# DLRM tower: another order for fills, Gram units and layer 1, and a last round written out by hand

## The chip, the cores and the metric

The kernel runs on 1 core of one Trainium2 chip. The metric is the device time of an execution in microseconds (us). Its engines are called PE (TensorE: matrix products and transposes), ACT (ScalarE), DVE (VectorE), POOL (GpSimd, which issues the gathers) and SP (SyncE, which issues most other transfers). They run side by side, each through its own instructions in order, and wait for each other by semaphores.

## The reference

For each of 2048 samples, 26 embedding rows of 128 values are looked up in 26 tables, and together with a dense row they are multiplied with each other in pairs; the products and the dense row go through three dense layers.

```python
e = jnp.stack([tbl_0[ids[:, 0]], ..., tbl_25[ids[:, 25]]], axis=1)      # 2048 x 26 x 128
sd = jnp.einsum('bfd,bd->bf', e, dense)
ss = jnp.einsum('bfd,bgd->bfg', e, e)
pairs = ss[:, iu, ju]                                                   # 325 pairs f < g
h = jnp.concatenate([dense, sd, pairs, dense], axis=1)
h = jnp.maximum(h @ W_top1 + b_top1, 0.0)                               # 607 -> 512
h = jnp.maximum(h @ W_top2 + b_top2, 0.0)                               # 512 -> 256
y = h @ W_top3                                                          # 256 -> 1
```

## The kernel before, in words

The samples are worked on in 8 rounds (`PAIRS`) of 256. In round i the vectors of the 27 features of each sample are brought, feature dimension on the partitions, into `vecs`, and then every sample's 27 x 27 products are made.

*Where the vectors come from.* Sixteen tables are gathered row by row: POOL (`gather`, line 333) issues 4 indirect DMAs of 128 rows per chunk into one of 9 row buffers, 8 chunks to a round. PE turns each chunk by 4 transposes into the one PSUM bank `turn_ps` (`turn`, line 719), and ACT copies it into `vecs` (`turn`, line 401). Such a pair is called a fill here; there are 8 in a round, and PE's next fill waits (`turned_moved`) until ACT has copied the one before. Ten small tables are held on the chip, split in an upper and a lower part (fp32r), and looked up for 512 samples at a time: DVE builds a one-hot of 4 blocks (`build_onehot`, line 530, two buffers), PE multiplies it with both parts, 8 matmuls to a half (`look_up`, line 706), and ACT takes the result (`take`, line 372), the half of the first round directly to `vecs` or by way of `staged`. From `staged`, `place_first` and `place_second` (lines 384 and 389) copy several tables at once into `vecs` when a round begins. `place_dense` (line 396) copies the dense row. The look-ups for the next 512 samples are spread over two rounds: three tables in the front part (`tables_ahead`) and two between the Gram units (`tables_between`). Rounds 6 and 7 have fewer: the front part of round 6 holds the last three, and between its Gram units and in round 7 there are none.

*Gram units.* `gram(i, u, half)` (line 728) multiplies the 27 vectors of each of 32 samples with themselves. `vecs[:, s, :]` is both operands, 27 columns wide. A round has 4 units of 2 halves. The trace shows 64 pairs of a weight load and a matmul for the 32 samples of a half, since an fp32 matmul appears there as two. The units alternate between two banks `gram_ps`. Unit 0 waits for the placed tables (`chip_placed`), the dense row and the first 4 fills, unit 2 for the other 4 fills. DVE copies each unit to `products` (`move_gram`, line 545).

*From products to the layers.* SP writes the products of a round to DRAM (`write_products`) and reads them back in 12 transfers (`read_dots`) so that each pair becomes a partition of `dots`. ACT's and DVE's `split` (lines 407 and 564) make an upper and a lower fp32r part. Layer 1 of round i-1 is done in round i in 4 chunks of 12 matmuls (`layer1`, line 748); `relu1` (ACT) and `lower_h1` (DVE) take it out. Layer 2 (`layer2`, line 766, two halves of 12 matmuls) and layer 3 (`layer3`, line 777) of round i-2 are done in round i, with `relu2` on ACT and `mix` and `move_y` on DVE.

*The order.* All of it is written out by hand in each engine's program: PE's from line 797 on, ACT's in `second_half_of_512` (odd rounds, line 442), `first_half_of_512` (even rounds, line 471) and the loop at line 490, DVE's at line 624. `LAST` is 7. PE's round 7 stands apart: layer 2 of round 5, fills 0 to 3, `layer3`, units 0 and 1, fills 4 and 5, half of layer 1 of round 6, fill 6, the other half, fill 7, units 2 and 3. Behind it comes the tail: layers 2 and 3 of round 6 and all layers of round 7, with the products written and read in two parts, and 12 matmuls (`IDLE_MATMULS`, line 915) whose result nothing reads.

## Time and profile before

| what | us |
|---|---|
| median of 3 runs (lowest to highest) | 391.06 (390.47 to 394.71) |
| the profiled execution's own time | 392.72 |
| its span, first to last instruction | 390.8 |
| PE busy, 5636 matmuls | 342.6 |
| POOL busy | 254.4 |
| DVE busy | 243.3 |
| ACT busy | 174.6 |
| mean granted TensorE clock | 0.943 of full speed |

An engine's busy time counts the time in which at least one of its instructions ran, not the time between them; the device time is set by the chain of waits through the engines. The profile's chain that ended last is 68% PE. All profile rows come from the one profiled execution and count from its span's start.

### The profile page before, as it was taken

How to read it: one execution, taken by the hardware profiler on the slowest of the kernel's cores; microseconds unless marked ns; L12 is line 12 of the kernel's file. 1: busy time of each engine (PE TensorE's matmuls, PEld its weight loads, DVE VectorE, ACT ScalarE, POOL GpSimd, SP SyncE). 2: the span in 40 equal slices, each digit the busy share in tenths (PEclk: the TensorE clock that was granted, in tenths of full speed). 3: DMA queues.
4: the chain of work that ended last, by engine and by line, in shares of the span. 5: the costliest groups of instructions: out<-in, count | busy, mean ns of one | idle time of the engine just before them, and what ended most of it. 6: DMA issues, size and time to landing. Idle time of an engine off the chain costs nothing.

```text
span 390.8 us, 12538 instructions
## 1 busy us (share of the span) xinstructions
PE 342.6 (88%) x5636; PEld 277.2 (71%) x5636; DVE 243.3 (62%) x196; ACT 174.6 (45%) x217; POOL 254.4 (65%) x270
## 2 busy tenths in 40 slices
PE   3999998959899989998999989898999887458695
PEld 1666666746787878777978878787878777348595
DVE  4999999668918972887559764796389321102222
ACT  3445545045640684068423853466317743713211
POOL 6777777777777777777777777777777776002100
PEclk9999999978999999999999999999999996655789
DMA  7998112355323664365426752565336424101020
GB/s 200 255 242 288 47 50 53 83 169 144 90 84 84 192 99 118 83 192 88 129 57 191 123 123 57 170 144 99 81 111 173 71 57 140 38 3 54 13 66 0
DMA packets 33252, 43.58 MB, mean 112 GB/s; under 512 B 20457, under 2 KB 22212, under 8 KB 33200
## 3 DMA queue, kind: packets, MB, share of 16 engines
q1 hardware_dynamic: 24017, 25.82, 24.1%
q0 software_dynamic: 8416, 16.88, 19.3%
q8 instruction: 44, 0.72, 0.8%
q10 hardware_dynamic: 767, 0.09, 0.2%
q14 instruction: 8, 0.07, 0.1%
HBM read 35.67 MB, written 7.09 MB: 109 GB/s over the span
## 4 chain that ended last, share of the span: by engine, by line
PE 68%; issue 13%; ACT 8%; DVE 7%; DMA 2%; ACTq 1%; SPq 0%; DVEq 0%
PE look_ps L715 31%; PE mlp_ps L760 11%; PE gram_ps L741 10%; PE turn_ps L725 8%; DVE onehot L542 6%; ACT vecs L366 5%; PE mlp_ps L774 4%; PE mlp_ps L702 2%; ACTq L510 1%; DMA table_raw<-in_tbl 1%; DMA bounce<-products 1%; ACT w_hi L366 1%; PE look_ps L880 0%; ACT staged L366 0%; DVE w_lo L603 0%
## 5 line engine op out<-in xcount | busy, mean ns | idle before, releaser
L341 POOL DMA_INDIRECT rows<-in_tbl,ids_sb x256 | 249.6, 975 | 79.1 <-issue 77.1
L542 DVE TENSOR_TENSOR onehot<-ids_wide,row_ps 125x2048 fp32r<-125x2048 int32 x60 | 136.5, 2284 | 17.5 <-PE look_ps L715 17.5
L715 PE MATMUL look_ps<-onehot,table_hi 125*128 125x512 f32 x320 | 134.8, 421 | 9.9 <-DVE onehot L542 5.6
L715 PE MATMUL look_ps<-onehot,table_lo 125*128 125x512 f32 x320 | 127.8, 399 | 0.0
L366 ACT ACTIVATE vecs<-turn_ps 128x512 f32<-128x512 f32 x64 | 78.0, 1218 | 78.5 <-PE turn_ps L725 78.2
L715 PEld LDWEIGHTS look_ps<-onehot,table_hi 125*128 125x128 f32 x320 | 61.5, 192 | 29.6 <-issue 8.4
L715 PEld LDWEIGHTS look_ps<-onehot,table_lo 125*128 125x128 f32 x320 | 61.6, 192 | 11.1
L741 PEld LDWEIGHTS gram_ps<-vecs 128*27 128x27 f32 x4096 | 44.9, 108 | 30.5 <-issue 22.4
L741 PE MATMUL gram_ps<-vecs 128*27 128x27 f32 x4096 | 54.2, 196 | 13.9 <-issue 9.5
L553 DVE COPY products<-gram_ps 128x432 f32<-128x432 f32 x32 | 19.3, 606 | 61.8 <-PE gram_ps L741 61.7
L725 PE MATMUL turn_ps<-ident,rows 128*128 128x128 f32 x256 | 42.4, 291 | 13.5 <-ACT vecs L366 13.5
L366 ACT ACTIVATE vecs<-staged 128x1280 f32<-128x1280 f32 (+2 forms) x15 | 31.9, 2125 | 40.7 <-issue 40.7
L725 PEld LDWEIGHTS turn_ps<-ident,rows 128*128 128x128 f32 x256 | 31.3, 147 | 25.1 <-ACT vecs L366 16.0
L542 DVE TENSOR_TENSOR onehot<-mlp_ps,row_id 125x2048 fp32r<-125x2048 f32 x20 | 44.9, 2288 | 0.7 <-PE look_ps L715 0.7
L366 ACT ACTIVATE vecs<-look_ps 128x256 f32<-128x256 f32 x25 | 18.2, 728 | 54.2 <-PE gram_ps L741 31.2
L760 PE MATMUL mlp_ps<-dots_hi,w_hi 128*128 128x256 f32 x112 | 21.1, 313 | 2.3 <-ACT dots_hi L366 2.3
L361 POOL DMA_DIRECT2D dots<-bounce x7 | 4.1, 608 | 28.9 <-DMA bounce<-products 28.9
L366 ACT ACTIVATE staged<-look_ps 128x256 f32<-128x256 f32 (+1 forms) x40 | 20.5, 519 | 2.2 <-PE look_ps L715 1.9
L568 DVE TENSOR_TENSOR dots_lo<-dots,dots_hi 128x256 fp32r<-128x256 f32 x7 | 3.0, 425 | 25.6 <-ACT dots_hi L366 25.6
L760 PE MATMUL mlp_ps<-dots_hi,w_lo 128*128 128x256 f32 x112 | 18.3, 288 | 0.0
L760 PE MATMUL mlp_ps<-dots_lo,w_hi 128*128 128x256 f32 x112 | 18.3, 288 | 0.0
L760 PEld LDWEIGHTS mlp_ps<-dots_hi,w_hi 128*128 128x128 f32 x112 | 15.8, 199 | 3.1 <-issue 2.7
(75 smaller groups left out, 246.5 us busy)
## 6 DMA issues: line engine op xcount, KB each, us to landing
ids_wide<-in_ids_t SPq DMA_DIRECT2D x30, 256.0 KB
bounce<-products SPq DMA_DIRECT2D x7, 864.0 KB, 3.8
table_raw<-in_tbl SPq DMA_DIRECT2D x10, 448.0 KB
rows<-in_tbl,ids_sb POOLq DMA_INDIRECT x256
dots<-bounce SPq DMA_DIRECT2D x84, 26.0 KB
dots<-in_dense_t SPq DMA_DIRECT2D x8, 128.0 KB
w_raw<-in_w_rows SPq DMA_DIRECT2D x4, 256.0 KB, 17.8
bounce<-products SPq DMA_DIRECT2D x2, 432.0 KB, 2.4
```

Of the source, the lines that this page charges most:

```text
L341: nc.gpsimd.indirect_dma_start(out=rows[:, buffer, at, :], out_offset=None, in_=table[gathered[g]], in_offset=bass.IndirectOffsetOnAxis(ap ...
L361: pool.dma_start(to, source).then_inc(last_by_pool_landed, DMA)
L366: return nc.scalar.activation(out_ap, in_ap, ACT.Copy)
L510: act.dma_start(to, source).then_inc(last_dots_landed[k], DMA)
L542: nc.vector.tensor_tensor(onehot[:, n % ONEHOTS], ids.unsqueeze(1).to_broadcast([TP, MH, WIDE]), rows_at.unsqueeze(2).to_broadcast([TP, MH ...
L553: nc.vector.tensor_copy(to[:, :, at:at + GROUPS_PER_UNIT], gram_ps[n % 2][:, :, 0:V].rearrange("p g v -> p v g")).then_inc(gram_moved, 1)
L702: nc.tensor.matmul(mlp_ps[x % 2][0:TP].rearrange("p a s -> p (a s)"), ident[0:X, x:x + 1].to_broadcast([X, TP]), ids_first_f, start=True, ...
L715: last = nc.tensor.matmul(look_ps[x % 2][:], part[:, x, m, :], onehot[:, n % ONEHOTS, m % MH, :], start=(m == 0 and part is table_hi), sto ...
L725: last = nc.tensor.transpose(turn_ps[:, at, :], rows[:, c % ROW_BUFFERS, at, :], ident[:])
L741: last = nc.tensor.matmul(gram_ps[n % 2][j * QUAD:j * QUAD + V, g, 0:V], vecs[:, s, :], vecs[:, s, :], start=True, stop=True)
L760: last = nc.tensor.matmul(mlp_ps[c // 2][:, c % 2, :], w[:, k, c * P:(c + 1) * P], d[:, k, :], start=((w, d, k) == terms[0]), stop=((w, d, ...
L774: last = nc.tensor.matmul(mlp_ps[m][:, 0, :], w[:, c, m * P:(m + 1) * P], h[:, c, :], start=(t == 0 and c == 0), stop=(t == 2 and c == C1 ...
```

## The change

In rounds 1 to 6 each of PE's fills 0 to 4 moves by a place or so: fill 0 stands in front of the first look-up, fill 1 in front of that of the second table, fill 2 in front of that of the third, fill 3 between its two halves, and fill 4 behind the first chunk of layer 1 and the first Gram half; fills 5 and 6 each move behind one more Gram half. ACT's program follows: fill 0 before `relu2`, the `split` behind fill 3, and in even rounds the second `relu2` behind the placing copy. In round 6, where no look-ups stand between Gram units, layer 2 of round 5 does. In round 7 layer 2 is gone from the front, Gram halves alternate with fills and chunks of layer 1, and all of layer 1 of round 6 with both `relu1` comes before fill 7. The copy of the first five staged tables in round 7 goes from ACT to DVE, in one operation with a semaphore of its own. Neither kernel has an unread matmul in rounds 1 to 7, and the 12 of the tail stay.

```diff
--- before.py
+++ after.py
@@ -153,6 +153,7 @@
         looked_up = sem("looked_up")
         looked_moved = sem("looked_moved")
         chip_placed = sem("chip_placed")
+        chip_placed_by_dve = sem("chip_placed_by_dve")
         turned = sem("turned")
         turned_moved = sem("turned_moved")
         gram_ready = sem("gram_ready")
@@ -447,10 +448,10 @@
                 if to_come < DOUBLES:
                     take(to_come, 0)
                     take(to_come, 1)
+                turn(i, 0)
                 if i >= 2:
                     relu2(i - 2, 0)
                 place_second(d, (2, 3, 4))
-                turn(i, 0)
                 for x in tables[0:1]:
                     take(to_come, x)
                 if i >= 2:
@@ -461,47 +462,57 @@
                     take(to_come, x)
                 place_dense(i)
                 turn(i, 2)
-                if i < LAST:
-                    split(i - 1)
                 turn(i, 3)
+                split(i - 1)
                 for x in tables[2:3]:
                     take(to_come, x)
-                turn(i, 4)
+
+            def last_round():
+                act.wait_ge(gram_ready, LAST * UNITS)
+                turn(LAST, 0)
+                for m in range(C2):
+                    relu2(LAST - 2, m)
+                turn(LAST, 1)
+                place_second(LAST // 2, (5, 6, 7, 8, 9))
+                turn(LAST, 2)
+                place_dense(LAST)
+                turn(LAST, 3)
+                turn(LAST, 4)
+                split(LAST - 1)
+                turn(LAST, 5)
+                turn(LAST, 6)
+                relu1(LAST - 1, 0)
+                relu1(LAST - 1, 1)
+                turn(LAST, 7)
 
             def first_half_of_512(i):
                 d, tables = tables_ahead(i)
                 act.wait_ge(gram_ready, i * UNITS)
                 take(d, 5)
+                turn(i, 0)
                 relu2(i - 2, 0)
-                turn(i, 0)
                 take(d, 6)
-                relu2(i - 2, 1)
                 place_first(d)
                 take(d, tables[0])
+                relu2(i - 2, 1)
                 turn(i, 1)
                 place_dense(i)
                 take(d, tables[1])
                 turn(i, 2)
+                turn(i, 3)
                 split(i - 1)
-                turn(i, 3)
                 take(d, tables[2])
-                turn(i, 4)
-
-            for i in range(1, PAIRS):
+
+            for i in range(1, LAST):
                 if i % 2:
                     second_half_of_512(i)
                 else:
                     first_half_of_512(i)
-                turn(i, 5)
-                if i == LAST:
-                    split(i - 1)
-                turn(i, 6)
-                if i < LAST:
-                    turn(i, 7)
+                for t in range(4, FILLS):
+                    turn(i, t)
                 relu1(i - 1, 0)
                 relu1(i - 1, 1)
-                if i == LAST:
-                    turn(i, 7)
+            last_round()
             copy(dots_hi[:, KT - 1], dots[:, KT - LAST % 2]).then_inc(last_hi, 1)
             act.wait_ge(split_lo, LAST)
             act.wait_ge(last_written[1], DMA)
@@ -630,6 +641,10 @@
                     build_onehot(d, x, 1)
                     if i == 1:
                         split_w1(2, 1)
+                if i == LAST:
+                    dve.wait_ge(gram_ready, LAST * UNITS)
+                    nc.vector.tensor_copy(vecs[:, :, G + 1:G + 1 + EARLY].rearrange("d s x -> d x s"),
+                                          staged[:, 1:2 * EARLY:2]).then_inc(chip_placed_by_dve, 1)
                 if i >= 2:
                     mix(i - 2)
                 for x in tables[2:3]:
@@ -728,7 +743,9 @@
             def gram(i, u, half):
                 n = i * UNITS + u
                 if u == 0 and half == 0:
-                    pe.wait_ge(chip_placed, (i + 1) * X)
+                    pe.wait_ge(chip_placed, (i + 1) * X - (EARLY if i == LAST else 0))
+                    if i == LAST:
+                        pe.wait_ge(chip_placed_by_dve, 1)
                     pe.wait_ge(dense_placed, i + 1)
                 if u % (UNITS // TILES) == 0 and half == 0:
                     pe.wait_ge(turned_moved, i * FILLS + (u // (UNITS // TILES) + 1) * CHUNKS)
@@ -812,29 +829,29 @@
                 d, (a, b, c) = tables_ahead(i)
                 if i >= 2:
                     layer2(i - 2, 0)
+                turn(i, 0)
                 look_up(d, a, 0)
-                turn(i, 0)
                 look_up(d, a, 1)
                 if i >= 2:
                     layer2(i - 2, 1)
+                turn(i, 1)
                 look_up(d, b, 0)
-                turn(i, 1)
                 look_up(d, b, 1)
                 if i >= 2:
                     layer3(i - 2)
+                turn(i, 2)
                 look_up(d, c, 0)
-                turn(i, 2)
+                turn(i, 3)
                 look_up(d, c, 1)
-                turn(i, 3)
-                turn(i, 4)
                 layer1(i - 1, 0)
                 gram(i, 0, 0)
-                turn(i, 5)
+                turn(i, 4)
                 layer1(i - 1, 1)
                 gram(i, 0, 1)
+                turn(i, 5)
                 layer1(i - 1, 2)
+                gram(i, 1, 0)
                 turn(i, 6)
-                gram(i, 1, 0)
                 layer1(i - 1, 3)
                 turn(i, 7)
                 gram(i, 1, 1)
@@ -843,30 +860,32 @@
                     for half in (0, 1):
                         for x in tables[u - 2:u - 1]:
                             look_up(d, x, half)
+                        if not tables and half:
+                            layer2(i - 1, u - 2)
                         gram(i, u, half)
 
 
-            layer2(LAST - 2, 0)
             turn(LAST, 0)
-            layer2(LAST - 2, 1)
             turn(LAST, 1)
+            layer3(LAST - 2)
             turn(LAST, 2)
             turn(LAST, 3)
-            layer3(LAST - 2)
-            for u in (0, 1):
-                gram(LAST, u, 0)
-                gram(LAST, u, 1)
+            gram(LAST, 0, 0)
             turn(LAST, 4)
+            gram(LAST, 0, 1)
+            layer1(LAST - 1, 0)
+            gram(LAST, 1, 0)
             turn(LAST, 5)
-            layer1(LAST - 1, 0)
             layer1(LAST - 1, 1)
+            gram(LAST, 1, 1)
             turn(LAST, 6)
             layer1(LAST - 1, 2)
             layer1(LAST - 1, 3)
             turn(LAST, 7)
-            for u in (2, 3):
-                gram(LAST, u, 0)
-                gram(LAST, u, 1)
+            gram(LAST, 2, 0)
+            gram(LAST, 2, 1)
+            gram(LAST, 3, 0)
+            gram(LAST, 3, 1)
 
             def last_layer2(i, upper, lower, ready):
```

## Rows read from the trace of the kernel before

**Rows 1.** Windows: us; busy PE, PEld, DVE, ACT, POOL; PEclk; DMA; GB/s.

```profile
127.00:168.00 41.00, 39.64 (x705) 32.95 (x704) 28.72 (x23) 20.06 (x27) 30.93 (x34) 1.00 0.52 119
326.00:370.00 44.00, 27.97 (x624) 25.72 (x625) 6.01 (x12) 18.10 (x19) 7.40 (x11) 0.62 0.18 51
```

**Rows 2.** Timeline of GpSimd: start us, us, what, idle before.

```profile
329.25 0.94 POOL L341 DMA_INDIRECT rows<-in_tbl,ids_sb  x1 [0.30 <-issue]
```

**Rows 3.** Waits of PE, 99:326 us: total us, times, longest.

```profile
PE turn_ps L725 <- ACT vecs L366: 7.6, 6, 1.3
PE look_ps L715 <- ACT staged L366: 1.8, 2, 1.0
```

**Rows 4.** Timeline of PE in round 6.

```profile
306.63 0.60 PE L725 MATMUL turn_ps<-ident,rows 128*128 128x128 f32 x4
308.50 0.66 PE L725 MATMUL turn_ps<-ident,rows 128*128 128x128 f32 x4 [1.26 <-ACT vecs L366]
...
309.92 0.62 PE L760 MATMUL mlp_ps<-dots_lo,w_hi 128*128 128x256 f32 x4
```

**Rows 5.** Timeline of ACT in round 6.

```profile
305.63 1.19 ACT L366 ACTIVATE dots_hi<-dots 128x256 fp32r<-128x256 f32 x2
307.27 1.17 ACT L366 ACTIVATE vecs<-turn_ps 128x512 f32<-128x512 f32 x1 [0.45 <-PE turn_ps L725]
```

**Rows 6.** Timeline of DVE in round 6.

```profile
302.34 2.29 DVE L542 TENSOR_TENSOR onehot<-ids_wide,row_ps 125x2048 fp32r<-125x2048 int32 x1
306.85 0.42 DVE L568 TENSOR_TENSOR dots_lo<-dots,dots_hi 128x256 fp32r<-128x256 f32 x1 [2.22 <-ACT dots_hi L366]
307.19 0.95 DVE L569 TENSOR_TENSOR dots_lo<-dots,dots_hi 128x768 fp32r<-128x768 f32 x1
...
320.59 1.28 DVE L560 SCALAR_TENSOR_TENSOR dots_lo<-mlp_ps,dots_hi 128x512 fp32r<-128x512 f32 x2
```

**Rows 7.** Timeline of PE, end of round 6.

```profile
320.09 1.73 PE L741 MATMUL gram_ps<-vecs 128*27 128x27 f32 x125 [0.38 <-ACT vecs L366]
322.87 1.82 PE L741 MATMUL gram_ps<-vecs 128*27 128x27 f32 x128 [1.05 <-issue]
326.32 0.29 PE L741 MATMUL gram_ps<-vecs 128*27 128x27 f32 x3 [1.64 <-issue]
```

**Rows 8.** DMA queues, 320:327 us: packets, MB, share of the engines.

```profile
q8 instruction: 2, 0.03, 1.7%
```

**Rows 9.** Timeline of ACT, last round.

```profile
334.31 2.77 ACT L366 ACTIVATE vecs<-staged 128x1280 f32<-128x1280 f32 x1
...
362.64 1.08 ACT L418 ACTIVATE onehot<-mlp_ps 128x512 fp32r<-128x512 f32 x2 [1.52 <-PE mlp_ps L760]
```

**Rows 10.** Timeline of PE, last round.

```profile
341.24 2.96 PE L741 MATMUL gram_ps<-vecs 128*27 128x27 f32 x205 [0.82 <-ACT vecs L366]
347.09 0.85 PE L741 MATMUL gram_ps<-vecs 128*27 128x27 f32 x51 [2.90 <-issue]
...
353.67 1.19 PE L760 MATMUL mlp_ps<-dots_hi,w_hi 128*128 128x256 f32 x4 [2.30 <-ACT dots_hi L366]
...
356.37 1.05 PE L760 MATMUL mlp_ps<-dots_hi,w_hi 128*128 128x256 f32 x4
...
359.61 0.72 PE L760 MATMUL mlp_ps<-dots_hi,w_hi 128*128 128x256 f32 x4
...
364.84 1.35 PE L741 MATMUL gram_ps<-vecs 128*27 128x27 f32 x138 [1.80 <-ACT vecs L366]
368.15 1.61 PE L741 MATMUL gram_ps<-vecs 128*27 128x27 f32 x118 [1.95 <-issue]
```

**Rows 11.** Timeline of SyncE's queue, last round.

```profile
327.29 0.32 SPq L273 DMA_DIRECT2D bounce<-products  x1
332.77 6.22 SPq L282 DMA_DIRECT2D dots<-bounce  x15
```

**Rows 12.** Windows, around 83 us.

```profile
83.20:89.90 6.70, 4.51 (x13) 3.63 (x14) 3.43 (x3) 3.92 (x4) 5.09 (x6) 0.50 0.73 223
```

## The prediction

> **What bounds the kernel now.** I read the views in this order: the windows table by stage, the waits, the timeline of one steady round, then the last round. The windows [rows 1] show two regimes. In a steady round TensorE (PE) is busy 39.64 of 41 us at a granted clock of 1.00 (2.4 GHz); between 326 and 370 us, the last round, it is busy 27.97 of 44 us at 0.62, so mostly at the 1.2 GHz level; the tail, 370 to 391, is a chain through DRAM that no order of the last round shortens. So the steady rounds are bound by PE and by the few waits that interrupt it; the last round by handshakes between PE and ScalarE (ACT). GpSimd's gathers are no bound: one costs 0.94 us busy and 0.30 of issue, without a break, and the last of 256 ends at 330.2 [rows 2], while the fill that needs it stands behind the layer 1 matmuls of 359.61 [rows 10]. They have 29 us to spare.
>
> In rounds 1 to 6 PE's one repeated wait is `turn` on ACT: 7.6 us in 6 waits of at most 1.3 [rows 3]. Round 6 shows it: fill 3 at 306.63, 1.26 us idle, fill 4 at 308.50 [rows 4], since one PSUM bank serves all fills and ACT's copy of fill 3 runs from 307.27 to 308.44 [rows 5].
>
> **Part 1, the six steady rounds.** Fill 3 now stands between the two look-ups of table c, fill 4 behind layer 1's first chunk and a Gram half. The 1.26 us goes, and something else is late next: layer 1. It needs ACT's split (2 activations, 1.19 us [rows 5]) and, from its ninth matmul, VectorE's (DVE) lower part, which takes 307.19 + 0.95 - 306.85 = 1.29 us [rows 6]. In the kernel before both are done before layer 1, right behind fill 4. Now ACT does the split behind fill 3. The second look-up of c is held by its one-hot (302.34 to 304.63 [rows 6]) and keeps its time, 304.7 to 306.55. Fill 3 leaves PE at about 304.9; ACT copies it to 306.1, splits to 307.1. Layer 1 starts at 307.15 (0.6 us idle), does 8 matmuls (the row of 4 at 309.92 gives 0.115 us each, 0.93 us), waits for DVE until 307.1 + 1.35 = 308.45 (0.4 us idle), ends at 309.0. Fill 4 adds 0.36: 309.36 against 310.5 before. That is 1.1 us a round, 6.6 us for six. Behind ACT's split stands only the copy of table c (0.95 us), whose vecs half Gram unit 0 needs at about 309; it is there at 307.9. The odd rounds also let fill 0 run where a look-up waited for ACT's `staged` copy (1.8 us in 2 waits [rows 3]): 0.36 us each, mostly swallowed by the one-hots behind it; I take 0.4 in all. `relu2` of the upper half is done later in even rounds, behind the placing copy; DVE's `mix` has two one-hots in front of it and should hide that, else one one-hot is late by up to 0.5 us. From fill 4 on each fill is followed by at least a layer 1 chunk (1.4 us) before the next; a fill with ACT's copy takes 0.6 + 1.2 us, so at most 0.1 us shows. Part 1: 7.0 us; bounds: 1 (all of the wait reappears at layer 1) and 8.5 (7.6 and some 0.9 of the other waits).
>
> **Part 2, the end of round 6.** Gram units 2 and 3 have nothing between them: 125 matmul pairs, 1.05 us of "issue", 128 pairs, 1.64 us of "issue", 3 pairs [rows 7]. In that window the instruction queue moved 2 packets, 0.03 MB [rows 8], one per stop. So I read a block as about 128 load-and-matmul pairs, and the time from one resumption to the next, 326.32 - 322.87 = 3.45 us, as the fastest pace of blocks; Gram pairs use a block up in 1.4 to 1.8 us. The Trainium skill says, in "Runtime: NRT & Kernel Launch", section Instruction fetch mechanics, that blocks of 256 instructions are prefetched and that this is hidden because instructions issue more slowly than blocks arrive. The block size agrees with these rows, the hiding doesn't: by that sentence the gaps would have another cause and would stay, which is rival 4.
>
> The change puts layer 2 of round 5 here, 12 pairs a half, 1.4 us at full clock by layer 1's 0.115. Its first half needs both `relu1` and both `lower_h1`, done at 320.59 + 1.28 = 321.87 [rows 6] (they don't move against fill 7). In times of the old trace: Gram half at 320.1 to 320.8, 1.2 us idle, layer 2 to 323.4, two Gram halves to 324.8, layer 2 to 326.2, and the last half, with about 0.8 us of block wait left, to 327.4. Before, this point was 326.6; so 0.8 us is lost here and both halves of layer 2 are done, which before stood at the head of the last round, at the low clock.
>
> **Part 3, the last round**, still in old times. Before, ACT copies placed tables, `relu2` and fill 0 in that order; PE stood for a placing copy of 2.77 us [rows 9]; the first four Gram halves ran 341.24 to 347.94 with a stop of 2.90 us, layer 1 waited for ACT's split (2.30 us) and took 2.70 us a chunk until 359.6, then about 1.4 [rows 10]. Now:
> ACT copies fill 0 at 328.0 to 329.2, `relu2` twice to 329.8, fill 1 at 330.0, the five late tables 330.9 to 333.5, fill 2 to 334.6, dense to 335.2. DVE places the first five tables meanwhile. The trace has no such copy: nearest are two DVE operations of 128x512 in 1.28 us [rows 6], by elements 1.6 us for 128x1280, and ACT's own copy of that shape, 2.77 [rows 9]. I take 1.6; at 2.77 it still ends near 330.2, far ahead of Gram unit 0, so it costs 0 (bounds 0 and 0.5, `mix` and `layer3` behind it). It slows gathers at most, which have 30 us.
> PE: fill 3 at 334.7, moved by 336.8; Gram half to 337.5; fill 4, moved by 339.5; Gram half.
> ACT's split then needs the products of round 6 back from DRAM. The write starts at 327.29, the 15 transfers issued after it run from 332.77 for 6.22 us to 338.99 [rows 11]; they land about 1 us later. With part 2's shift they land at 340.8 against ACT free at 339.5: the split starts at 340.8, hi is ready at 342.0. This wait is hidden today (layer 1 starts 14 us later, at 353.67).
> Layer 1 chunk 0 from 342.0, at the low clock after this thin stretch, 2.7 us as at 353.67: 344.7; Gram half (205 pairs in 2.96 us [rows 10], so 0.9): 345.6; fill 5 and chunk 1. If the clock rises here as it did at 359.6 after 6 us of layer 1 (before: 353.67 on), about 348, the rest goes at 0.115: chunk 1 and a Gram half to 349, fill 6, chunks 2 and 3 to 352.5; `relu1` twice (1.08 us [rows 9]) and fill 7 (1.2): 354.9; the last four Gram halves 4.9 us as before (364.84 to 369.76, with a stop of 1.95 us [rows 10]): 359.8, say 360.0. Bounds: 358 with the clock up one chunk earlier, 363 if it stays low.
> Before: 369.76. Part 2 and 3 together: 9.8 us (bounds 5 and 13).
>
> **Part 4, the tail.** 21.0 us from the last Gram to the end, by DMA write, reads, layer 1, layer 2. Its order is not changed, nor are its 12 unread matmuls. Cost 0; bounds -1 and +2.5, for a clock that stands differently.
>
> **Sum.** Own time of the profiled execution 392.72 us, its span 390.8 and 1.9 around. 7.0 + 9.8 + 0 = 16.8 us less: span 374.0, own time 375.9. The median of the three runs, 391.06, is 1.66 below the profiled one, so the forecast is 391.06 - 16.8 = 374.3 us.
>
> **Rivals.** 1: the clock stays low through the last round. PE's front part is now almost transposes. For: it was 0.62 on average with more work in it. Against: the first four layer 1 chunks raised it before. Layer 1 and Gram cost 3 us more: 377.5 us. The Trainium skill ("TensorE: Matmul & The Clock Gate", Part 4: PE-mode transpose) says transposes do not count as work for the clock as matmuls do; the rows here cannot separate this from a thin stretch, and by it the first fills of the round would certainly run low.
> 2: the wait moves instead of going: layer 1 waits as long in the steady rounds as fill 4 did. For: the split now begins only behind fill 3's copy. Against: the 0.6 + 0.4 us worked out. Part 1 gives 1: 380.3 us.
> 3: slower. Layer 1's new waits in each steady round drop the clock. Before, it stood at half from 83.2 to 89.9 us [rows 12], 6.7 us, behind round 0's Gram units with their stops, and fell again behind the stops of [rows 7]. Such a fall costs up to 3.4 us. Once in each of six rounds is 20.4 us: 391.06 - 16.8 + 20.4 = 394.7 us. It decides from five such falls on. Against: 1.26 us idle in each round never made it fall.
> 4: the "issue" stops have another cause and stay (2.69 us in round 6, 2.90 in the last): 1.9 us of the first and 2.9 of the second are in my sum, so 379.1 us.
>
> **How the numbers follow.** Forecast 0.55 (own range 371 to 377), rival 1 0.15, rival 2 0.12, rival 3 0.04, rival 4 0.06, and 0.08 for a faster clock in the last round and less loss at layer 1, near 369. Range: 369.0 to 382.0, which holds all but about 0.13 (rivals 1 and 2 together 383.5, 3, and below 369). A run tells about 1%, 3.9 us, from no change: under 387 us is faster. Faster 0.93 (rival 3 and a margin left out), within 1% 0.03, slower 0.04.
>
> **What would show it.** Right: no `turn` wait of about 1.26 us in steady rounds, but layer 1 waits on `dots_hi` and `dots_lo` of 0.3 to 0.7 us; steady rounds 1.1 us shorter; the last gather still at about 329; layer 2 of round 5 between Gram halves at full clock, with one idle of about 1.2 us; in the last round ACT's split ended by DMA, then 9.8 us less from fill 7 of round 6 to the last Gram. Wrong: steady rounds of the old length (rival 2), new dips of the clock (rival 3), "issue" stops between spaced Gram halves (rival 4), a tail that differs from 21 us by over 2.

## The result and the profile after

The changed kernel takes 377.42 us (median of 4 runs, 376.90 to 377.92) against 391.69 us for the kernel before (390.47 to 394.71, now 4 runs). The ratio is 0.9624, 95% interval 0.9566 to 0.9683: 14.3 us less. The forecast was 374.3, in a range of 369 to 382. The profiled execution has an own time of 377.92 us and a span of 376.1. An execution more than 1.5% above the fastest of its kernel is left out of the ratios; below this concerns one of w12_warm and one of v2_split_pad.

The trace is cut at two places that both kernels have: PE's fill 7 of round 6, and the start of the last Gram matmul.

| stretch of the profiled execution | before, us | after, us | less |
|---|---|---|---|
| start to fill 7 of round 6 | 318.2 | 312.8 | 5.4 |
| from there to the last Gram matmul | 51.3 | 41.7 | 9.6 |
| from there to the end of the span | 21.3 | 21.6 | -0.3 |

The middle stretch, in the same way: from fill 7 of round 6 to the last Gram matmul of that round 8.2 us before and 9.5 after, from there to fill 3 of the last round 12.3 and 7.6, from fill 3 to fill 7 23.8 and 17.2, and from fill 7 to the last Gram matmul 7.1 and 7.4.

The waits of PE after, 99 to 318 us (total us, times, longest), answer to [rows 3]:

```profile
PE mlp_ps L777 <- ACT dots_hi L367: 2.6, 5, 0.5
PE gram_ps L758 <- issue: 1.5, 2, 0.8
PE mlp_ps L791 <- DVE dots_lo L571: 1.2, 1, 1.2
PE look_ps L730 <- ACT staged L367: 0.8, 2, 0.4
```

The wait of `turn` on ACT is gone from the list, and with fill 0 in the gap a look-up waits 0.8 us for `staged` where it was 1.8. In its place layer 1 (line 777) waits for ACT's `dots_hi`, 2.6 us in 5 waits where `turn` had 7.6 in 6, and Gram has a wait that no engine ends ("issue"), 1.5 us. PE's timeline of round 6 after, beside [rows 4]:

```profile
299.67 0.60 PE L740 MATMUL turn_ps<-ident,rows 128*128 128x128 f32 x4
...
302.61 0.71 PE L777 MATMUL mlp_ps<-dots_hi,w_hi 128*128 128x256 f32 x4 [0.48 <-ACT dots_hi L367]
...
303.84 0.73 PE L777 MATMUL mlp_ps<-dots_lo,w_hi 128*128 128x256 f32 x4
...
305.32 0.66 PE L740 MATMUL turn_ps<-ident,rows 128*128 128x128 f32 x4
```

Fill 3 now stands in front of the second look-up of table c, layer 1 starts 0.48 us late, and its lower part starts at 303.84 where 303.16 and four times 0.115 would give 303.6. ACT's timeline has the split behind the copy of fill 3:

```profile
300.31 1.23 ACT L367 ACTIVATE vecs<-turn_ps 128x512 f32<-128x512 f32 x1 [1.16 <-PE turn_ps L740]
301.27 1.19 ACT L367 ACTIVATE dots_hi<-dots 128x256 fp32r<-128x256 f32 x2
```

The end of round 6 and the last round on PE, beside [rows 7, 10]:

```profile
316.66 0.71 PE L791 MATMUL mlp_ps<-dots_hi,w_hi 128*128 128x256 f32 x4 [1.17 <-DVE dots_lo L571]
...
318.21 2.04 PE L758 MATMUL gram_ps<-vecs 128*27 128x27 f32 x128
320.17 0.74 PE L791 MATMUL mlp_ps<-dots_hi,w_hi 128*128 128x256 f32 x4
...
324.43 0.66 PE L740 MATMUL turn_ps<-ident,rows 128*128 128x128 f32 x4 [1.36 <-ACT vecs L367]
...
329.91 1.12 PE L740 MATMUL turn_ps<-ident,rows 128*128 128x128 f32 x4 [2.67 <-ACT vecs L367]
332.49 0.97 PE L758 MATMUL gram_ps<-vecs 128*27 128x27 f32 x64 [1.47 <-ACT vecs L367]
...
337.14 1.20 PE L777 MATMUL mlp_ps<-dots_hi,w_hi 128*128 128x256 f32 x4 [1.74 <-ACT dots_hi L367]
...
341.56 0.72 PE L777 MATMUL mlp_ps<-dots_hi,w_hi 128*128 128x256 f32 x4
...
349.55 1.37 PE L758 MATMUL gram_ps<-vecs 128*27 128x27 f32 x138 [1.81 <-ACT vecs L367]
353.12 1.61 PE L758 MATMUL gram_ps<-vecs 128*27 128x27 f32 x118 [2.20 <-issue]
```

Layer 2 of round 5 (line 791) waits 1.17 us for DVE and runs at full clock; 128 Gram pairs in 2.04 us stand where there were two stops of 1.05 and 1.64 us. Layer 1's first chunk starts at 337.14 instead of 353.67. At 341.56 its matmuls are fast again. The last 256 pairs still have their stop, 2.20 us. On DVE, ACT and SyncE's queue:

```profile
323.60 1.69 DVE L646 COPY vecs<-staged 128x1280 f32<-128x1280 f32 x1
```

```profile
326.08 2.77 ACT L367 ACTIVATE vecs<-staged 128x1280 f32<-128x1280 f32 x1
...
334.54 1.19 ACT L367 ACTIVATE vecs<-turn_ps 128x512 f32<-128x512 f32 x1 [2.31 <-PE turn_ps L740]
335.85 1.15 ACT L367 ACTIVATE dots_hi<-dots 128x256 fp32r<-128x256 f32 x2
```

```profile
323.71 0.32 SPq L274 DMA_DIRECT2D bounce<-products  x1
328.35 6.23 SPq L283 DMA_DIRECT2D dots<-bounce  x15
```

DVE's placing copy takes 1.69 us. ACT's split starts at 335.85, 0.12 us behind the end of its copy of fill 4 (334.54 + 1.19). The reads of the products are issued until 334.58, and the last of them landed at 335.82, by the updates of its semaphore in the trace: so it was DMA that held the split, for 0.1 us. In a second trace of the same kernel (after_again) it held it for 0.36 us:

```profile
337.29 1.15 ACT L367 ACTIVATE dots_hi<-dots 128x256 fp32r<-128x256 f32 x2 [0.36 <-DMA dots<-bounce]
```

### The profile page after: what moved, and what is told of

The parts are those of the page before. It is cut to its first block, busy times and chain, and to the rows that moved or that the text cites. A ratio compares the mean times of both kernels' runs of the same rounds, so it can differ in the third digit from the quotient of the medians.

```text
span 376.1 us, 12536 instructions
## 1 busy us (share of the span) xinstructions
PE 337.7 (90%) x5636; PEld 271.4 (72%) x5636; DVE 244.1 (65%) x197; ACT 171.2 (46%) x215; POOL 257.4 (68%) x270
## 4 chain that ended last, share of the span: by engine, by line
PE 66%; issue 13%; DVE 8%; ACT 6%; DMA 3%; SPq 2%; ACTq 1%; DVEq 0%
PE look_ps L730 30%; PE gram_ps L758 10%; PE mlp_ps L777 10%; PE turn_ps L740 7%; DVE onehot L553 4%; PE mlp_ps L791 4%; PE mlp_ps L717 2%; ACT dots_hi L367 2%; DMA bounce<-products 2%; ACT vecs L367 2%; DVE dots_lo L580 2%; SPq L283 1%; ACTq L521 1%; DMA table_raw<-in_tbl 1%; DVE w_lo L614 1%
## 5 line engine op out<-in xcount | busy, mean ns | idle before, releaser
L342 POOL DMA_INDIRECT rows<-in_tbl,ids_sb x256 | 252.6, 987 | 79.0 <-issue 76.5
L367 ACT ACTIVATE vecs<-staged 128x1280 f32<-128x1280 f32 (+2 forms) x13 | 29.1, 2241 | 34.1 <-issue 34.1
L367 ACT ACTIVATE vecs<-look_ps 128x256 f32<-128x256 f32 x25 | 17.3, 694 | 58.5 <-PE gram_ps L758 31.0
L740 PEld LDWEIGHTS turn_ps<-ident,rows 128*128 128x128 f32 x256 | 29.4, 146 | 12.7 <-issue 5.3
L777 PEld LDWEIGHTS mlp_ps<-dots_lo,w_hi 128*128 128x128 f32 x112 | 15.3, 193 | 1.6 <-DVE dots_lo L580 1.6
```

The lines of the kernel that those rows point to most:

```text
L342: nc.gpsimd.indirect_dma_start(out=rows[:, buffer, at, :], out_offset=None, in_=table[gathered[g]], in_offset=bass.IndirectOffsetOnAxis(ap ...
L367: return nc.scalar.activation(out_ap, in_ap, ACT.Copy)
L740: last = nc.tensor.transpose(turn_ps[:, at, :], rows[:, c % ROW_BUFFERS, at, :], ident[:])
L777: last = nc.tensor.matmul(mlp_ps[c // 2][:, c % 2, :], w[:, k, c * P:(c + 1) * P], d[:, k, :], start=((w, d, k) == terms[0]), stop=((w, d, ...
```

## The experiments

Each ratio below is against runs of the kernel before on the same chip, whose medians lie between 391.3 and 391.7 us. What tells more is the same cut of each profiled execution:

| kernel | time, us | to fill 7 of round 6 | to the last Gram | to the end |
|---|---|---|---|---|
| before | 391.69 | 318.2 | 51.3 | 21.3 |
| after | 377.42 | 312.8 | 41.7 | 21.6 |
| after_again | 377.38 | 313.2 | 42.3 | 20.8 |
| s1_steady_only | 386.06 | 313.3 | 49.9 | 20.8 |
| s2_last_only | 382.95 | 318.5 | 42.0 | 20.9 |
| s3_layer2_back | 379.59 | 315.3 | 42.3 | 20.4 |
| s4_place_on_act | 384.38 (one run) | 317.4 | 44.3 | 20.8 |
| g1_units_together | 383.74 (one run) | 318.0 | 43.6 | 20.3 |
| p5_pad | 377.17 (one run) | 314.0 | 39.1 | 22.3 |
| p5_timed | 377.05 | 314.9 | 37.5 | 20.9 |
| p12_pad | 378.03 | 314.7 | 40.4 | 20.3 |
| v1_split_early | 376.12 | 313.1 | 41.5 | 21.0 |
| v2_split_pad | 372.80 | 312.1 | 38.9 | 21.1 |

(w12_warm is not in the table; its section says why.)

**Are there two separate gains?** s1_steady_only takes the changed order for rounds 1 to 6 and leaves layer 2 of round 5 and round 7 as before (first diff, against the changed kernel); s2_last_only does the opposite (second diff, PE's part for rounds 1 to 6).

```diff
-                        if not tables and half:
-                            layer2(i - 1, u - 2)
...
+            layer2(LAST - 2, 0)
             turn(LAST, 0)
+            layer2(LAST - 2, 1)
             turn(LAST, 1)
...
```

```diff
                 turn(i, 2)
-                look_up(d, c, 0)
+                look_up(d, c, 1)
                 turn(i, 3)
-                look_up(d, c, 1)
+                turn(i, 4)
                 layer1(i - 1, 0)
                 gram(i, 0, 0)
-                turn(i, 4)
...
```

> The changed order in rounds 1 to 6 alone; layer 2 of round 5 and the whole last round stand as in the kernel before. Theory (two separate gains that add up): 5.4 us less than the kernel before, as fill 7 of round 6 came 5.4 us earlier in the changed kernel: 386 us, the stretch from that fill to the last Gram matmul 51 to 52 us as before. Rival (the gain of the last round needs the denser rounds, or the other way round): less than 3 or more than 8 us.

> The changed last round, with layer 2 of round 5 between Gram halves of round 6 and the copy on DVE; rounds 1 to 6 otherwise as before. Theory: 9.6 us less than the kernel before: 382 us, with six waits of about 1.26 us of fill 4 still there. Rival (not additive): under 7 or over 12 us less.

s1 takes 386.06 us, ratio 0.9877 (0.9826 to 0.9928), 5.3 us less than before; s2 takes 382.95, ratio 0.9794 (0.9744 to 0.9844), 8.4 us less. Together 13.7, against 14.3 for both at once. In s1 the stretch to fill 7 of round 6 is short and the next one nearly as before; in s2 it is the other way round. The waits of PE in s2, 99 to 318 us, are those of the kernel before:

```profile
PE turn_ps L743 <- ACT vecs L367: 7.6, 6, 1.3
```

The two gains add up within what 4 runs tell (the intervals are 4 us wide); the first theory holds.

**What layer 2's move is worth.**

```diff
-                        if not tables and half:
-                            layer2(i - 1, u - 2)
...
+            layer2(LAST - 2, 0)
             turn(LAST, 0)
+            layer2(LAST - 2, 1)
             turn(LAST, 1)
             layer3(LAST - 2)
```

> The changed kernel with layer 2 of round 5 back at the head of the last round, in front of fills 0 and 1. Theory (layer 2 matters since it fills a stretch where PE would stop for instruction blocks, and since it is out of ACT's chain at the head of the last round): the end of round 6 is 1.0 us shorter at fill 7 to last Gram (stops of 1 and 1.6 us come back in place of layer 2), the last round 4 to 5 us longer, in all 3 to 4 us slower than the changed kernel: 381 us. Rival (the last round is bound by the products of round 6 coming back from DRAM, so layer 2 is hidden at its head): within 1 us of the changed kernel.

379.59 us, ratio 0.972 (0.9661 to 0.978), 2.2 us slower than the changed kernel with intervals that overlap. In the traces the stretch to the last Gram is 0.6 us longer than in the changed kernel's and as long as in after_again's; most of the slower time, 2.5 us, stands in rounds 1 to 6, whose program is the same. PE's timeline shows the stops back, and layer 2 at the low clock:

```profile
319.98 1.78 PE L758 MATMUL gram_ps<-vecs 128*27 128x27 f32 x128 [0.96 <-issue]
323.71 0.24 PE L758 MATMUL gram_ps<-vecs 128*27 128x27 f32 x3 [1.95 <-issue]
323.88 1.22 PE L791 MATMUL mlp_ps<-dots_hi,w_hi 128*128 128x256 f32 x4
```

From the last Gram matmul of round 6 to fill 3 it takes 10.7 us instead of 7.6, 3.1 more, where 4 to 5 were expected. But the end of round 6 is 1.0 us shorter, from fill 3 to fill 7 it is 0.8 shorter and from there 0.6, since the clock fell and rose at other moments. So the move gains 3 us at the head and gives 2.4 back. In the traces that is the rival's number, within 1 us, though not for its reason; that the move pays on the whole isn't shown.

**The copy on DVE.**

```diff
                 relu2(LAST - 2, m)
+                place_second(LAST // 2, (0, 1, 2, 3, 4))
                 turn(LAST, 1)
...
-                if i == LAST:
-                    dve.wait_ge(gram_ready, LAST * UNITS)
-                    nc.vector.tensor_copy(vecs[:, :, G + 1:G + 1 + EARLY].rearrange("d s x -> d x s"),
```

> The changed kernel with the copy of the five early tables back on ACT, behind relu2 and in front of fill 1. Theory (ACT is the chain at the head of the last round): ACT's 2.5 us come in full: fill 3 and the split 2.5 us later, 380 us. Rival (the split waits for the products from DRAM, which ACT's idle time covers): fill 4 is 2.5 us later but the split less, under 1.5 us in all.

One execution, 384.38 us, of which 4.6 us were lost before the edit, in rounds 1 to 6. From fill 7 of round 6 to the last Gram it takes 44.3 us, 2.6 more than the changed kernel and 2.0 more than after_again. ACT's timeline has both placing copies on its chain:

```profile
330.04 2.73 ACT L366 ACTIVATE vecs<-staged 128x1280 f32<-128x1280 f32 x1
...
333.55 2.76 ACT L366 ACTIVATE vecs<-staged 128x1280 f32<-128x1280 f32 x1
```

Counted from the last Gram matmul of round 6, fill 3 comes 2.2 us later than in the changed kernel and layer 1 1.9 us later; 0.6 us of the 2.6 were lost before that, where the program is the same. So nearly all of the 2.5 us comes, about 2 us, as far as one execution can tell.

**Are the "issue" stops block borders?** g1_units_together puts the four halves of units 0 and 1 of the last round together; the padding kernels put 5 or 12 matmuls, whose result nothing reads, behind fill 7 (second diff, p5_pad; p12_pad has range(12)).

```diff
             turn(LAST, 3)
             gram(LAST, 0, 0)
+            gram(LAST, 0, 1)
+            gram(LAST, 1, 0)
+            gram(LAST, 1, 1)
             turn(LAST, 4)
-            gram(LAST, 0, 1)
             layer1(LAST - 1, 0)
-            gram(LAST, 1, 0)
...
```

```diff
             turn(LAST, 7)
+            for _ in range(5):
+                nc.tensor.matmul(look_ps[0][:, 0:NS], w2_hi[:, 0, 0:P], w2_hi[:, 0, :], start=True, stop=True)
             gram(LAST, 2, 0)
```

> The changed kernel, but the four halves of Gram units 0 and 1 of the last round stand together behind fill 3, with fills 4 to 6 and layer 1 behind them. Theory (a block of instructions is 128 pairs and blocks come at best each 3.4 us): a stop of PE marked issue of 1 to 2.5 us inside these 256 pairs, and the last Gram 1 to 3 us later. Rival (the stops come from something else and the spacing is of no use): no stop there, last Gram within 0.5 us.

> The changed kernel with 5 unread matmuls (weights and data from w2_hi, into look_ps) behind fill 7 of the last round, in PE's idle 1.8 us in front of the last four Gram halves. Theory (stops stand at block borders): the stop moves from behind 138 of the 256 pairs to behind 133, and stays about 2.2 us long; the last Gram is within 0.3 us. Rival (the stop belongs to the Gram units, for instance to a bank or a semaphore): it stays behind 138.

> The same with 12 unread matmuls. Theory: the block border falls on the padding, in front of the 256 pairs, so that the next block is asked for 1.8 us earlier; the stop moves behind some 254 pairs or goes, and almost all Gram pairs run 2 us earlier; if the few left over wait for a third block, the gain is only there for a padding that puts the border exactly in front. Rival: the stop stays behind 138 pairs.

g1, PE:

```profile
337.56 2.61 PE L758 MATMUL gram_ps<-vecs 128*27 128x27 f32 x205 [1.47 <-ACT vecs L367]
341.85 0.62 PE L758 MATMUL gram_ps<-vecs 128*27 128x27 f32 x51 [1.68 <-issue]
```

A stop of 1.68 us is back inside 256 pairs, where the changed kernel has none in round 7 before its last four halves, and the stretch is 1.9 us longer, all of it between fill 3 and fill 7 (one execution). p5_pad, PE:

```profile
348.80 0.84 PE L886 MATMUL look_ps<-w_hi 128*128 128x256 f32 x5
350.85 2.48 PE L758 MATMUL gram_ps<-vecs 128*27 128x27 f32 x256 [1.22 <-ACT vecs L367]
...
355.71 0.28 PE L901 MATMUL look_ps<-onehot,w_hi 128*128 128x256 f32 x1 [1.71 <-issue]
```

p12_pad, PE:

```profile
347.55 1.67 PE L886 MATMUL look_ps<-w_hi 128*128 128x256 f32 x12
349.63 2.65 PE L758 MATMUL gram_ps<-vecs 128*27 128x27 f32 x254 [0.41 <-ACT vecs L367]
354.98 0.29 PE L758 MATMUL gram_ps<-vecs 128*27 128x27 f32 x2 [2.71 <-issue]
```

The stop stood behind 138 pairs. With 12 more in front it stands behind 254, which is 128 + 138 - 12: exactly what a border each 128 pairs gives. In w12_warm (below) 12 unread matmuls stand elsewhere, in the front part of the round, and the stop is behind 254 pairs too. With 5 more it stands behind 256 Gram pairs and 4 matmuls of layer 2, 260, where 133 + 128 would be 261.

The border at 133 no longer stops PE, which was expected otherwise. The instruction queue shows when its block came. In p5_pad it moved one packet between 348.0 and 350.8 us, so in front of the Gram halves, which start at 350.85 (packets, MB, share of the engines):

```profile
q8 instruction: 1, 0.02, 3.1%
```

In the changed kernel it moved none between 343.0 and 350.3 us, and the Gram halves start at 349.55. So with the 5 matmuls the next block was fetched while PE still waited for ACT. That a stop belongs to a place in the instruction stream and not to an operation is shown; that the time goes into fetching the block is read from the instruction queue's packets, one to a stop.

What this gave: in p5_pad the last Gram matmul starts 4.7 us behind fill 7 instead of 7.4. In p12_pad it is 7.9, since two pairs were left over and waited 2.71 us. In time neither is clear of the changed kernel: 377.17 us in one run, and 378.03 (ratio 0.9648, 0.96 to 0.9695).

> The changed kernel itself, beside the next one. Both theories: 377.4 us within its scatter; the trace shows how much rounds 1 to 6 vary between executions of the same program (theory: fill 7 of round 6 between 312 and 318 us, by stops of 0.7 to 2.5 us in odd rounds).

> The changed kernel with 5 unread matmuls behind fill 7 of the last round, timed. Theory (moving the block border off the last Gram halves gives 2 us, and the earlier split of the combined version the rest): 2 us less than the changed kernel beside it. Rival (the tail takes it back, and the combined version's gain is all from the split): within 0.7 us of it.

After_again 377.38 us (6 runs, 376.10 to 378.93), p5_timed 377.05 (375.12 to 378.54): ratios 0.9638 and 0.9641. The rival's number came out. In all three traces with the 5 matmuls, the combined version's among them, the last 256 pairs run in 2.5 us, and yet the whole kernel is not measurably faster. The profiled execution is p5_timed's fastest, 375.12. Rounds 1 to 6 took 1 to 2 us more in it and in p5_pad (314.9 and 314.0 us to fill 7 of round 6) than in the two traces of the changed kernel (312.8 and 313.2), with the same program up to there; a scatter of that size can hide 2 us. Whether it does so here, or something takes them back, isn't known.

**The wait of layer 1 in the steady rounds.**

```diff
                 turn(i, 2)
-                turn(i, 3)
                 split(i - 1)
+                turn(i, 3)
```

> The changed kernel with ACT's split in front of its copy of fill 3 in rounds 1 to 6, so that layer 1 need not wait behind that copy. Theory (what the steady rounds lost against the forecast is the wait of layer 1 for the split, 0.5 us on the upper and 0.2 on the lower part): 0.6 to 0.8 us a round, 4 us less than the changed kernel: 373.5 us, no wait of layer 1 on dots_hi. Rival (the products are not back from DRAM by then, or Gram unit 0 then waits for fill 3): within 1 us of the changed kernel, with a new wait of ACT for DMA or of Gram for fill 3.

376.12 us (372.92 to 377.47), ratio 0.9582 (0.9528 to 0.9635): 1.3 us less, not clear of the scatter. The waits of PE, 99 to 318 us:

```profile
PE gram_ps L758 <- issue: 4.8, 3, 2.0
PE mlp_ps L791 <- DVE dots_lo L571: 1.1, 1, 1.1
```

Layer 1 (line 777) waits no more, and from fill 7 to fill 7 rounds 4 and 6 take 39.0 and 38.3 us, where the changed kernel has 40.0 and 39.9. The 4 us that the theory forecast did not come. But the stops have grown from 1.5 to 4.8 us; round 2 takes 40.4 instead of 39.7 and round 5 42.6 instead of 41.1. The timeline of round 5:

```profile
265.94 0.54 PE L758 MATMUL gram_ps<-vecs 128*27 128x27 f32 x40
268.53 0.37 PE L758 MATMUL gram_ps<-vecs 128*27 128x27 f32 x24 [2.05 <-issue]
...
269.24 1.12 PE L777 MATMUL mlp_ps<-dots_hi,w_hi 128*128 128x256 f32 x4
...
271.01 1.05 PE L777 MATMUL mlp_ps<-dots_lo,w_hi 128*128 128x256 f32 x4
```

A stop of 2.05 us stands in the second Gram half, and behind it layer 1 runs at the low clock, 1.05 us for 4 matmuls where 0.62 is usual. Neither wait that the rival named appears, ACT for DMA or Gram for fill 3; what takes back the gain is the stops and, behind one of them, the clock.

**The low clock of the last round.**

```diff
             layer3(LAST - 2)
+            for _ in range(3):
+                nc.tensor.matmul(look_ps[0][:], w2_hi[:, 0, 0:P], w2_hi[:, 0:2, :].rearrange("p c n -> p (c n)"), start=True, stop=True)
             turn(LAST, 2)
...
```

> The changed kernel with 12 unread matmuls of 512 columns (from w2_hi into look_ps) in PE's idle time in the front part of the last round: 3 each behind layer 3, fill 2, fill 3 and the second Gram half. Theory (rival 1's price: the low clock of 13.7 us costs 2 to 3 us there): the low clock goes or gets shorter, layer 1's first chunk takes 1.4 instead of 2.8 us, from fill 7 of round 6 to the last Gram 39.5 us against 40.4 in the run with 12 unread matmuls elsewhere and 41.7 in the changed kernel. Rival (the head is bound by ACT and the transfers, the clock costs next to nothing, and the added matmuls delay fills): 41 us or more, the clock as before.

380.54 us (378.38 to 384.84), 379.43 without the slowest, ratio 0.9705 (0.9654 to 0.9755): not faster than the changed kernel, but about 2 us slower, with intervals that overlap. The profiled execution is the slowest, 384.84, so its sums are not compared. Its waits can be read:

```profile
342.81 0.71 PE L777 MATMUL mlp_ps<-dots_hi,w_hi 128*128 128x256 f32 x4 [2.60 <-ACT dots_hi L367]
```

```profile
338.69 1.21 ACT L367 ACTIVATE vecs<-turn_ps 128x512 f32<-128x512 f32 x1 [1.70 <-PE turn_ps L740]
341.51 1.15 ACT L367 ACTIVATE dots_hi<-dots 128x256 fp32r<-128x256 f32 x2 [1.62 <-DMA dots<-bounce]
```

Layer 1's first chunk ran at the full clock (0.71 us for the first 4 matmuls, 1.20 in the changed kernel) and started no earlier: ACT's split waited 1.62 us for the products to land. What a faster clock gives in front of the split was lost to the transfer in this execution. The theory falls in this form; what the low clock behind the split costs was not tried alone.

**Both together.**

> The changed kernel with ACT's split in front of fill 3 in rounds 1 to 6 and 5 unread matmuls behind fill 7 of the last round. Theory (the two effects add): the last four Gram halves run without a stop, as with 5 unread matmuls alone, 2 us less, and 1 us from the earlier split: 374 us, faster than the changed kernel's 377.4. Rival (what one wait gives up, the arrival of instruction blocks takes): 376 to 377 us, stops of 2 us in odd rounds.

372.80 us (6 runs, 369.38 to 375.31), 371.78 without the slowest, ratio 0.9493 (0.9445 to 0.954), an interval that doesn't touch the changed kernel's. It is the fastest version here, 4.6 to 5.6 us under the changed kernel. PE's last Gram halves, in one piece:

```profile
348.64 2.50 PE L758 MATMUL gram_ps<-vecs 128*27 128x27 f32 x256 [1.22 <-ACT vecs L367]
```

The sum is more than its parts measured alone (1.3 and 0.3 us); with the scatter of the single versions the rest stays open.

## Why the prediction was right, and where its sizes were off

The measured 377.42 us lies in the stated range, 3.1 us above the forecast and just outside the narrower 371 to 377 that went with it. (Rival 1's price of 3 us gives 377.3 us, not 377.5; it changes nothing.) Step by step, with the profiled executions, where 14.7 us came of the 16.8:

- *Part 1, 7.0 us forecast, 5.4 measured* (5.0 in after_again, 4.9 in s1). The mechanism is as described: the wait of fill 4 gone, layer 1 late by the split. The size of a round's gain is the step that was wrong: it was sized at 1.1 us, and from fill 7 to fill 7 rounds 2 to 6 are 0.8, 0.5, 0.6, 0.5 and 0.6 us shorter, 3.0 in place of 5.5. The other 2.3 us came before fill 7 of round 1, where the forecast had about 1.1, and that made up for half of the miss, by luck: the clock stood at its low level for 3.4 us there (85.5 to 88.9) and before for 6.8 (83.1 to 89.9), a term that the forecast did not have, and the gain there is not steady. After_again, with 3.4 us of the low level too, gained 1.2 us, and g1, with the same program up to there, 0.2.

  Three things make a round's gain smaller. Layer 1 was done 0.3 us later than worked out, counted from fill 7 of the round before. A fill between layer 1 and Gram costs 0.41 us of PE, not 0.36. And in odd rounds a new stop stands in the second Gram half, here of 0.71 us in round 3:

```profile
185.67 0.62 PE L758 MATMUL gram_ps<-vecs 128*27 128x27 f32 x51
187.00 0.30 PE L758 MATMUL gram_ps<-vecs 128*27 128x27 f32 x13 [0.71 <-issue]
```

  The prediction had named "issue" stops between spaced Gram halves as a sign of being wrong, for rival 4, and this sign did appear in a small way; its sum had such stops only where Gram halves stand back to back. Counted in matmuls by their order in the trace, the 128 in front of this stop take 3.2 us, less than the 3.45 that a block took at best; in the kernel before, the 128 in front of the same place take 3.5, and no stop follows. In round 5 it is 4.5 us in both orders, and only the new one stops, so the pace alone doesn't explain that one: its cause stays open. The stops of rounds 3 and 5 differ from execution to execution, and rounds 1 to 6 scatter with them: the time at fill 7 of round 6 lies between 312.8 and 318.0 us in the traces of kernels with the same program up to there; even rounds take 39.6 to 40.3 us in them, rounds 3 and 5 between 40.3 and 44.0. The 5.4 us are thus the most that part 1 gave in any of these traces; that it is a typical gain rests on s1's four runs, 5.3 us less with an interval from 2.8 to 6.8.
- *Part 2 and 3, 9.8 us forecast, 9.6 measured* (9.0 in after_again). The mechanism came as described, but the near match of the sum is in part luck, since its errors cancel. Worked out were 0.8 us lost at the end of round 6; it was 1.3 between fill 7 and the last Gram matmul of the round (in after_again 2.2, where the clock fell at 317.5 us, behind the 1.17 us wait of layer 2). From there fill 3 came after 7.6 us (7.3 forecast) and layer 1 after 14.8 (14.6). From layer 1's start to the last Gram matmul it took 17.4 us instead of 18.0: the clock rose at 341.5, 4.4 us behind the start of layer 1 and in front of chunk 1, where the prediction had taken 6 us, and the last stop was 2.20 us instead of 1.95. The copy on DVE was sized at 1.6 us and took 1.69. What was not taken apart: the 6.6 us between fill 3 and fill 7 hold both the new order and a clock that stood low for 13.7 us there and at the head instead of 30.7 (325.5 to 332.3 and 335.7 to 359.6 before). Two executions of the kernel with 5 unread matmuls, p5_pad and p5_timed, had 17.1 and 10.2 us of the low clock and 39.1 and 37.5 us for the stretch to the last Gram.
- *The split's wait* was put down to DMA, sized at 1.3 us (339.5 to 340.8). DMA ended it, but it was 0.1 us, and 0.36 in after_again; in the traces of the padding kernels, v1 and v2 there is none. With the clock kept up (w12_warm) it was 1.62 us.
- *Part 4, 0 forecast, 0.3 us lost.*
- *Rival 1* (low clock throughout) did not come: 0.64 granted from 323 to 342 us and 0.87 from 342 to 355. *Rival 2* is refuted by the wait list, 2.6 us at layer 1 where `turn` had 7.6, and by s1's 5.3 us. *Rival 3* did not come in this execution; in s4, g1 and v1 the clock fell in round 5 (in w12_warm in round 3), each time at or shortly behind a stop, and the round took 1.6 to 3.0 us longer than in the changed kernel, stop and fall together. That is the price of rival 3 in one round, far from the five it needed, and behind a stop of instructions, not behind layer 1's wait. *Rival 4* is refuted by the stops that are gone from the end of round 6 and from the first four Gram halves of the last round, and by those that move with the padding.
- The last gather was expected to stay at 329 and starts at 332.18; one gather's mean is 0.987 us instead of 0.975. Of these 3 us, 0.8 come with DVE's copy, as the prediction had allowed: the gather beside it, at 323.66, takes 1.77 us where 0.94 is usual. Nothing waited for it.

## What to carry to other kernels

When a wait between two engines is removed by reordering, look at once for the instruction that takes its place in the same stretch: here 7.6 us of waits became 2.6 on another operation and some stops that no engine causes. In these traces dense runs of very short instructions have a floor of their own, read here as the pace at which instructions arrive: 128 pairs each 3.45 us at best, where PE alone passes 256 in 2.5. Put long instructions between them, and see where the borders fall before reading a difference of 2 us as an effect of the edit. In a last round without filler work, take copies off the engine that carries the chain: the one copy moved to an idle engine was worth about 2 us.

## What the runs showed of the hardware that had not been expected

- A stop marked "issue" stands at a fixed distance in the instruction stream: with 12 more matmuls in front it moved from behind 138 of 256 pairs to behind 254, and with 5 to behind 260 (256 pairs and 4 matmuls of layer 2). PE waited 0.7 to 2.7 us there, in most cases behind pairs that had passed quickly.
- A block that is fetched during a wait of PE does not stop it: with 5 matmuls in an idle time of 1.8 us the stop of 2.20 us inside the 256 pairs was gone. The next one, behind 260, took 1.71 us.
- One execution differs from the next by up to 5 us at the same PE instruction, in kernels with the same program up to there and on several chips (312.8 to 318.0 at fill 7 of round 6), most of it in the odd rounds, where the stops are.
